# Cross attention with LayerNorm: the last unit's normalisation and affine as two DVE operations

## What was changed

In the last unit of the last group ACT's norm, Pool's two operations and DVE's shift are left out. DVE computes (y - mean) * gamma and then y * rstd + beta instead. Pool still computes rstd in every unit. Its last group is taken out of the loop and written as straight code. The four stores of the last unit wait for a semaphore of DVE's second operation.

```diff
             for t in range(TB):
-                sp.wait_ge(shifted, NU * TB - TB + t + 1)
+                sp.wait_ge(last_shifted, t + 1)
                 sp.dma_start(tokens(out, B - 1, UNITS - 1)[:, t, :], y32[:, UNITS - 1, t, :])\
...
             def norm(g, u, t):
+                if isinstance(g, int) and g == NG - 1 and u == UNITS - 1:
+                    return
                 act.wait_ge(shift_done, (g * UNITS + u) * TB + t + 1)
...
+            def finish(u, t):
+                k = (NU - UNITS + u) * TB + t + 1
+                y = y32[:, u, t, :]
+                if t == 0:
+                    dve.wait_ge(affine_in, 48)
+                dve.wait_ge(mean_done, k)
+                dve.scalar_tensor_tensor(y, y, mean_var[:, t, 0:1], gamma_b[:, :], ALU.subtract, ALU.mult)\
+                   .then_inc(last_centered, 1)
+                dve.wait_ge(rstd_done, k)
+                dve.wait_ge(last_centered, t + 1)
+                dve.scalar_tensor_tensor(y, y, rstd[:, t:t + 1], beta_b[:, :], ALU.mult, ALU.add)\
+                   .then_inc(last_shifted, 1)
+
             def shift_of(g, u, t):
 
+                if isinstance(g, int) and g == NG - 1 and u == UNITS - 1:
+                    return finish(u, t)
...
-            def group(g):
+            def group(g, last):
                 for u in range(UNITS):
                     for t in range(TB):
                         inv_std(g, u, t)
-                        affine(g, u, t)
-
-            with pool.Fori(0, NG) as g:
-                group(g)
+                        if not (last and u == UNITS - 1):
+                            affine(g, u, t)
+
+            with pool.Fori(0, NG - 1) as g:
+                group(g, False)
+            group(NG - 1, True)
```

More of the change, by code:

```diff
@@ L732, in output_phase @@
         normed, scaled, shifted, bo_filled = sem("normed"), sem("scaled"), sem("shifted"), sem("bo_filled")
+        last_centered, last_shifted = sem("last_centered"), sem("last_shifted")
         y_stored = [sem(f"y_stored{i}") for i in range(UNITS)]
```

## The program it belongs to

```python
attn = softmax_with_global_max(qh @ kh.T * mask) * mask      # per head and batch
out = attn @ vh -> (B, T, 1024)
out = out @ Wo + bo
x = out + residual
mu = jnp.mean(x, axis=-1, keepdims=True)
var = jnp.mean((x - mu) ** 2, axis=-1, keepdims=True)
return (x - mu) / jnp.sqrt(var + 1e-05) * gamma + beta
```

## Baseline

| what | value |
| --- | --- |
| time, median of 3 runs | 1731.3 us (1730.97 to 1731.58) |
| the profiled execution's own time | 1729.62 us |
| its span | 1727.8 us |
| PE busy | 1666.0 us (96%) |
| DVE busy | 1157.9 us (67%) |
| ACT busy | 945.0 us (55%) |
| POOL busy | 419.0 us (24%) |
| mean granted TensorE clock | 0.986 |

### One profiled run, no edit

How to read it: one execution, slowest core, us unless ns; L and a number is a source line. 1 busy time by engine, 2 the same in 40 slices (tenths; PEclk the granted TensorE clock), 3 DMA queues, 4 the chain that set the end, 5 groups by cost and what they waited for, 6 DMA issues and landing times. The chain is left out here.

```text
span 1727.8 us, 31110 instructions
## 1 busy us (share of the span) xinstructions
PE 1666.0 (96%) x11011; PEld 848.1 (49%) x11012; DVE 1157.9 (67%) x2362; ACT 945.0 (55%) x1417; POOL 419.0 (24%) x519
## 2 busy tenths in 40 slices
PE   4999999999999999999995999999999999999997
PEld 4435556465464654645542444444444444444443
DVE  7665555665556655566545887878787877887774
ACT  7755555555545555455544555555564556555542
POOL 0000000000000000000000555555555555555556
PEclk8999999999999999999997999999999999999999
DMA  7455354452644526445236456655655456555621
GB/s 232 147 200 172 119 211 161 161 188 103 225 147 175 188 84 243 140 172 193 74 146 223 159 199 243 231 215 193 234 223 190 190 221 243 218 209 204 243 107 65
DMA packets 81469, 315.01 MB, mean 182 GB/s; under 512 B 5392, under 2 KB 9616, under 8 KB 71696
## 3 DMA queue, kind: packets, MB, share of 16 engines
q1 hardware_dynamic: 81424, 314.41, 49.7%
HBM read 184.37 MB, written 130.02 MB: 182 GB/s over the span
## 5 line engine op out<-in xcount | busy, mean ns | idle before, releaser
L70 PE MATMUL ps_s<-x_hi,g_hi 128*128 128x512 f16 x1024 | 389.7, 381 | 7.5 <-ACT s L509 7.4
L72 PE MATMUL ps_s<-x_hi,g_lo 128*128 128x512 f16 x1024 | 389.3, 380 | 0.0
L71 PE MATMUL ps_s<-x_lo,g_hi 128*128 128x512 f16 x1024 | 389.3, 380 | 0.0
L79 PE MATMUL ps_o<-u,p_hi 128*128 128x512 f16 x1024 | 388.4, 379 | 0.0
L80 PE MATMUL ps_o<-u,p_hi 128*128 128x512 f16 x1024 | 388.1, 379 | 0.0
L81 PE MATMUL ps_o<-u,p_lo 128*128 128x512 f16 x1024 | 388.1, 379 | 0.0
L509 ACT ACTIVATE s<-ps_s,c_bias 128x512 f32<-128x512 f32 x256 | 176.0, 688 | 309.5 <-PE ps_s L72 306.3
L631 DVE TENSOR_TENSOR score_max<-score_max,tile_max 128x1 f32<-128x1 f32 x257 | 40.8, 159 | 315.6 <-ACT s L509 313.8
L898 ACT ACTIVATE p_hi<-ps_bc 128x512 f16<-128x512 f32 x256 | 149.4, 593 | 176.9 <-DVE ps_bc L988 174.9
L1079 POOL PARTITION_ALL_REDUCE key_max<-score_max x1 | 0.4, 377 | 917.0 <-issue 917.0
L1099 POOL TENSOR_TENSOR y<-y,gamma_b 128x512 f32<-128x512 f32 x128 | 162.8, 1272 | 192.6 <-ACT y L908 192.6
(11 more groups left out here) (87 smaller groups left out, 2367.9 us busy)
## 6 DMA issues: line engine op xcount, KB each, us to landing
scores<-s SPq DMA_DIRECT2D x30, 2048.0 KB, 7.6
s<-scores SPq DMA_DIRECT2D x30, 2048.0 KB, 7.8
x<-xT_in SPq DMA_DIRECT2D x32, 1024.0 KB, 9.5
u_halves<-u_out SPq DMA_DIRECT2D x64, 512.0 KB, 3.0
u<-u_halves SPq DMA_DIRECT2D x16, 2048.0 KB, 11.8
y<-x_in SPq DMA_DIRECT2D x32, 1024.0 KB, 10.2
out<-y SPq DMA_DIRECT2D x31, 1024.0 KB, 4.2
mask<-maskT_in SPq DMA_DIRECT2D x32, 256.0 KB, 10.4
```

Of the source, the lines that this page charges most:

```text
L70: pe.matmul(out, lhs_hi, rhs_hi, start=first, stop=False)
L71: pe.matmul(out, lhs_hi, rhs_lo, start=False, stop=False)
L72: return pe.matmul(out, lhs_lo, rhs_hi, start=False, stop=last)
L79: pe.matmul(out, lhs_hi, rhs_hi, start=False, stop=False, skip_group_check=True)
```

## Timing with the edit

The edit hardly moved the run time (-0.16%).

| what | before | after |
| --- | --- | --- |
| time, median of 17 runs each | 1730.97 us (1728.49 to 1732.04) | 1728.10 us (1726.32 to 1730.09) |
| ratio after to before | | 0.9984, 95% interval 0.9976 to 0.9991 |
| the profiled execution's own time | 1729.62 us | 1726.68 us |
| its span | 1727.8 us | 1724.9 us |
| DVE busy | 1157.9 us | 1163.3 us |

The kernel is 2.87 us faster, 0.16%: a small gain. Its interval, from about 1.6 to 4.2 us, does not reach zero.

The account below looks back on a forecast made before the run. The prediction took the last tile's chain, from mean and variance to store, as what bounds the end. Ending it at 1722.24 instead of 1725.29 takes 3.05 us off 1731.3, giving 1728.2 us, between 1727.3 and 1729.8.

Parts of the forecast that it names:

- only the last tile counts, and TensorE's last product sets its start: Last unit: the first three tiles cannot reach the end; TensorE's last product starts the last tile's normalisation, and does not move.
- DVE's signal would reach the store sooner than Pool's: At the last tile's store: DVE's signal may arrive a little sooner than Pool's; no size given.
- The sum, 3.05 us: Last tile's chain: its last operation ends at 1722.24 instead of 1725.29, 3.05 us off the chain.
- hidden behind the root: Last tile: DVE's first operation, about 1720.66 to 1721.35, runs while Pool takes the root, which ended at 1721.53.
- a standstill of Pool beside DVE: Last unit: Pool's two small operations stand still while DVE works on SBUF; root up to 0.7 us later, giving 1728.9 us.
- DVE's operation, put at 0.69 us: Last tile: a DVE operation on 128x512 f32 with both inputs in SBUF takes 0.69 us.
- the 1.62 us that the sum gave the stretch: Last tile: from mean and variance at 1720.62 to the second DVE operation's end at 1722.24.
- The time, 1728.2 us, and the class, within 0.2%: Whole kernel: 1728.2 us likeliest, 0.18% faster; chances 0.69 within 0.2%, 0.27 faster, 0.04 slower.
- Pool's straight code could hold the root and with it TensorE: Last group's first units: code fetch delays root, DVE's splits and TensorE; 7 us, 1735 us; slower by over 0.2%: 0.04.
- the wait of 0.6 us a tile: Last group's first units: TensorE idles 0.6 us at each of 12 tiles if fetching Pool's code holds the root.

## Looking back

### Why the prediction was right, and where its terms were off

**The main cause.** The kernel ended with a chain of one tile that no other engine's work covered: mean and variance, the root, shift, norm, times gamma, plus beta, store. The change cut the part behind mean and variance from 4.67 to 2.00 us; that is 2.67 us, against 2.87 us between the medians (ratio 0.9984, interval 0.9976 to 0.9991). The traces of two kernels that lie between the two split it:

| kernel | stretch from mean and variance to the last operation's end | saved by the step |
| --- | --- | --- |
| before | 4.67 us | |
| gamma and beta on DVE behind ACT's norm | 3.45 us | 1.22 us: two operations of 0.69 instead of 1.26 us, with shorter gaps |
| shift and norm gone, two fused DVE operations behind the root | 2.54 us | 0.91 us |
| the first of them beside the root (the change) | 2.00 us | 0.54 us |

**That only the last tile counts, and TensorE's last product sets its start: right for this change.** The last residual started 0.41 us after the start of TensorE's last matmul, before and after, and DVE had stood idle for 1.50 us ahead of it in the changed kernel. From the last operation to the end of the span there were 2.5 to 2.6 us in every kernel traced, so what left the chain left the time; that DVE's signal would reach the store sooner than Pool's was not seen (2.56 us against 2.51 us). It is no rule for every such change: with ACT's norm kept and only gamma and beta on DVE, DVE was still busy with the tile before when TensorE was done, and mean and variance came 0.12 us later. Of the 1.22 us that its stretch was shorter 1.08 us were left at the end.

**The sum, 3.05 us: the right mechanism, with two terms mis-sized.** The sum had the first DVE operation "hidden behind the root" with the root as long as before. Measured, the root took 0.87 instead of 0.56 us, and so the second operation waited 0.3 us more. The cause is shown: with the first DVE operation moved behind the root the root took 0.55 us, and with that operation beside it but y kept in PSUM instead of SBUF it took 0.55 us as well, and the stretch was 1.68 us. Writing into SBUF is not what does it: a root beside which DVE read one tensor from PSUM and one from SBUF and wrote an f16 result into SBUF took 0.55 us too. So it is DVE's reading of two SBUF tensors that holds up Pool's root. The Trainium skill, in "SBUF — State Buffer", section "Who interferes with whom", says that a DVE instruction with two SBUF inputs contends with a GpSimd instruction that reads SBUF, and that one with at most one SBUF input does not (outside the modes with two ports). The traces agree for the root, with 0.87 against 0.55 us. For the addition of epsilon, which reads SBUF as well, they show no hold-up: it started 0.04 us after the DVE operation in the last tile and took 0.19 us, as with DVE idle. The prediction did name a standstill of Pool beside DVE as something that could shrink the gain, with up to 0.7 us; it was 0.32 us, and it was left out of the sum, where it belonged. The second term is DVE's operation, put at 0.69 us from a row whose operation reads two SBUF tensors but has constants as its scalars; with a column of SBUF as its scalar it took 0.75 us with no work of Pool's beside it. The two mis-sized terms, 0.32 and 0.06 us, are the whole difference between the 1.62 us that the sum gave the stretch and the 2.00 us measured.

**The time, 1728.2 us, and the class, within 0.2%: right.** The median is 1728.10 us. That the time was hit more closely than the sum is chance: 2.67 us off the kernel before would be 1728.6 us by the 1731.3 us that the prediction started from, and the median of the kernel before was itself 1731.3 us over 3 runs and 1730.97 us over 17. Single runs of the kernel before and of the changed one spread over 3.5 us or more, which is more than the gain.

**That Pool's straight code could hold the root and with it TensorE: did not happen.** With that code alone changed the kernel took 1731.58 us against 1731.06 us, ratio 1.0002 (0.9993 to 1.0011), and all roots of its last group took 0.55 us. No run showed the wait of 0.6 us a tile that was feared.

### What to carry to other kernels

Where a kernel ends with the dependent chain of one tile, write down that stretch alone, from the last product to the last operation's end; what leaves it leaves the time one for one, however little it is of any engine's busy time, as long as the engine that took the work over is free again when the last product comes. When work is moved beside another engine's short operation, ask which memories both read: two SBUF inputs on DVE made a 0.55 us Pool operation last 0.87 us, while one input in PSUM left it alone. For a gain of 0.2% single runs decide nothing; the last stretch was 4.67 us in two traces whose spans were 1727.8 and 1730.4 us.

### What the runs showed of the hardware

- Pool's root of 128x1 elements took 0.87 to 0.93 us beside a DVE operation with two SBUF inputs. In the last tile it ended 0.40 us after that DVE operation did (1721.56 against 1721.16), in the unit's other three tiles 0.42 us after it (in the first 1706.56 against 1706.14). That fits a Pool read which waits for the DVE operation's end and then has a fixed rest, but DVE operations as alike as these, 0.75 to 0.78 us, do not prove it.
- Not all of Pool's work beside that operation was held: in the last tile the addition of epsilon started 0.04 us after it, and took its usual 0.19 us. Why, no run here tells.
- A DVE operation of 128x512 f32 took 0.75 to 0.78 us where its scalar was a column of SBUF (mean or rstd), whether its first tensor lay in SBUF or PSUM, and 0.69 us as tensor with tensor or with a constant. That the column is the cause is likely from these rows; no run varied it alone.
